# Four changes at the seams of a six-layer kernel: a norm's last tile, the order of a rotation, a buffer's filling and two weight loads

### What is the reference?

```python
# x (16, 64, 128), ctx_768 (16, 1601, 96), all float32
x = x + xattn0(layernorm(x), ctx_768)           # 8 heads of 64
x = x + attn0(layernorm(x))                     # 16 heads of 8, causal, rotated q and k
x = x + ffn0(layernorm(x))                      # 16 heads of 64 ("wide"), then 31 experts (top 3) + 1 shared, 128 hidden
x = x + xattn1(ctx_768, layernorm(x), mask)     # 2 heads of 64, context and latents as keys
x = x + attn1(layernorm(x))                     # 16 heads of 8, strided causal mask, biases, no rotation
x = x + ffn1(x)                                 # rms norm, 8 experts (top 2) + 1 shared, 512 hidden
# an expert layer, with e over the experts
h = act(einsum('td,edh->teh', flat, ew1) + eb1[None, :, :])
out = einsum('teo,te->to', einsum('teh,eho->teo', h, ew2) + eb2, gates)
```

### What does the change do?

The last tile's norm, turn and copy go to the end of the cross-attention's own block, in both cross-attentions, and in the second also fillers around them. In the rotated attention the keys are rotated and spread before the queries. In the second attention V is zeroed in the block before (V is now allocated ahead of it; `sq` and `qn` share the place of `probs`), and `both` is set at the end of the block and not at its start. The first experts' weights (4 of the first layer, 3 of the second) are loaded and split during the wide heads and the second attention. The hunks that only rename `sq[:]` and `qn[:]` are left out.

```diff
@@ -484,6 +484,7 @@
                 project.values(pe, 0, 1)
+                lead.turn(pe, 2, 7)
@@ -556,6 +557,8 @@
                 lead.copy(act, 1, 1)
+                lead.copy(act, 2, 7)
+                lead.copied.wait(act, 3)
@@ -620,6 +623,7 @@
                 by_pair(pool, pool_batch)
+                lead.root(pool, 1)
@@ -729,6 +733,8 @@
                 dve.wait_ge(x_steps, 1 + 8 * PAIRS)
+                lead.part(dve, 1)
+                lead.rows(dve, 1, 7, 8)
                 norm_steps.close(chain.n)
@@ -918,7 +924,8 @@
-def small_heads_stage(nc, m, name, mask_bf, wo, bo, eps, eps2, lead, project, gain=None, gain_col=None, angles=None):
+def small_heads_stage(nc, m, name, mask_bf, wo, bo, eps, eps2, lead, project, gain=None, gain_col=None, angles=None,
+                      ahead=None):
@@ -937,13 +944,18 @@
         by_cos, by_sin = sb("by_cos", [P, 2, BANK]), sb("by_sin", [P, 2, BANK])
-        last = len(lead.parts) - 1
         with nc.Block() as block:
+            if ahead is not None:
+                @block.sync
+                def _(sp):
+                    for i in range(ahead.unroll):
+                        ahead.load(sp, i, i)
+
             @block.tensor
...
                     for b in range(2):
-                        operands_ready.wait(pe, 4 * t + 2 * b + 2)
+                        operands_ready.wait(pe, 3 + b if t == 0 and project.rope else 4 * t + 2 * b + 2)
                         if t >= 1:
@@ -992,8 +1004,6 @@
                 def first_pairs_rotated():
-                    lead.turn(pe, 2, 7)
-                    lead.copied.wait(pe, 3)
                     project.product(pe, 0, 1, 4)
@@ -1008,8 +1018,6 @@
                 def first_pairs():
-                    lead.turn(pe, 2, 4)
-                    lead.copied.wait(pe, 3)
                     project.product(pe, 0, 1, 5)
@@ -1101,13 +1109,11 @@
                 if project.rope:
-                    lead.copy(act, 2, 7)
                     copy_values(0, 1)
...
                     copy_projected(1, 0, 1)
-                    lead.copy(act, 2, 4)
                     copy_projected(0, 1, 5)
@@ -1145,18 +1151,30 @@
                         copied.wait(pool, 2 if j == 0 else 4)
-                    if j == 0 and project.rope:
-                        own.wait(pool, 6)
                     if j == PAIRS and project.rope:
...
                         sm.scores_ready.wait(pool, j - 1)
+                    spread_queries(b, cols)
+                    spread_keys(b, cols)
+
+                def spread_queries(b, cols):
                     nc.gpsimd.tensor_tensor(q2[:, b], m.qT[:, cols].unsqueeze(1).broadcast_to([P, 2, S]),
...
                                             ).then_inc(operands_ready.sem, 1)
+
+                def spread_keys(b, cols):
                     nc.gpsimd.tensor_tensor(kb[:, b], m.kT[:, cols].unsqueeze(1).broadcast_to([P, HP, S]),
...
                                             ).then_inc(operands_ready.sem, 1)
+
+                def first_operands():
+                    own.wait(pool, 3)
+                    for b in range(2):
+                        spread_keys(b, slice(b * S, (b + 1) * S))
+                    own.wait(pool, 6)
+                    for b in range(2):
+                        spread_queries(b, slice(b * S, (b + 1) * S))
@@ -1175,13 +1193,14 @@
-                lead.root(pool, last)
-                project.set_values(pool)
-                if angles is not None:
-                    angles.set_rows(pool)
+                if project.rope:
+                    project.set_values(pool)
                 for t in range(PAIRS):
-                    for b in range(2):
-                        operands(2 * t + b)
+                    if t == 0 and project.rope:
+                        first_operands()
+                    else:
+                        for b in range(2):
+                            operands(2 * t + b)
                     if t in (1, 2) and project.rope:
@@ -1189,12 +1208,20 @@
                 for t in range(PAIRS - 3, PAIRS):
+                    if ahead is not None and t < PAIRS - 1:
+                        ahead.split(pool, t - PAIRS + 3, 0)
                     root(t)
...
                         gain_row(t - 1)
+                if ahead is not None:
+                    for i in range(2, ahead.unroll):
+                        ahead.split(pool, i, 0)
+                    ahead.weights_split.wait(pool, 2 * ahead.unroll)
                 if gain is not None:
...
                     gained.wait(pool, PAIRS)
+                if angles is not None:
+                    angles.set_rows(pool)
@@ -1241,7 +1268,7 @@
                 def add_first(n):
-                    own.wait(dve, 3 * n + 2)
+                    own.wait(dve, 5 - 3 * n)
                     V.tensor_tensor((m.qT, m.kT)[n][:, 0:BANK], by_cos[:, n], by_sin[:, n], ALU.add).then_inc(own.sem, 1)
@@ -1252,19 +1279,16 @@
-                lead.part(dve, last)
                 if project.rope:
-                    rotate(0, 0, (2, 3), 1)
-                    lead.rows(dve, last, 7, 8)
-                    add_first(0)
                     rotate(1, 0, (6, 0), 3)
                     add_first(1)
+                    rotate(0, 0, (2, 3), 1)
+                    add_first(0)
                     front(0)
...
                 else:
-                    lead.rows(dve, last, 7, 8)
                     add_bias(0, 2)
@@ -1444,7 +1468,7 @@
-def wide_heads_stage(nc, m, dram):
+def wide_heads_stage(nc, m, dram, ahead):
@@ -1475,6 +1499,8 @@
                     context.load(sp, i)
+                    if i < ahead.unroll:
+                        ahead.load(sp, i, i)
@@ -1765,6 +1793,7 @@
         s, probs = sb("s", [P, 2, ALL, P]), sb("probs", [P, 2, ALL, P])
+        sq, qn = probs[:, 0, 0:PAIRS, :], probs[:, 1, 0:PAIRS, :]
         tops, mx, mrow = sb("tops", [P, ALL // 2, P]), sb("mx", [P, P]), sb("mrow", [P, 1])
@@ -1872,7 +1901,9 @@
                         key_recips(j + 1)
-                for part in range(2):
+                lead.root(pool, 0)
+                project.set_values(pool)
+                for part in (1, 2):
                     lead.root(pool, part)
@@ -2017,6 +2048,9 @@
                             keys(pe, j + 2, p)
+                    if j == BATCHES:
+                        pe.wait_ge(k_squared, 4 * BATCHES)
+                        keep_busy(nc, m, 4, 9)
                     if j > 0:
@@ -2026,7 +2060,6 @@
                     if j == BATCHES:
-                        pe.wait_ge(k_squared, 4 * BATCHES)
                         lead.turn(pe, 0, 4)
@@ -2038,6 +2071,8 @@
                 project.values(pe, 0, 2)
+                keep_busy(nc, m, 3, 8)
+                lead.turn(pe, 2, 4)
@@ -2144,6 +2179,8 @@
                 copy_attn(act, PAIRS - 1)
+                lead.copy(act, 2, 4)
+                lead.copied.wait(act, 3)
@@ -2290,6 +2327,8 @@
                 dve.wait_ge(x_updated, PAIRS)
+                lead.part(dve, 2)
+                lead.rows(dve, 2, 7, 8)
                 norm_steps.close(chain.n)
@@ -2361,8 +2400,6 @@
             def _(sp):
-                for i in range(unroll):
-                    fl.load(sp, i, i)
                 for i in range(min(2, n_stats)):
@@ -2446,7 +2483,7 @@
                         up_made.wait(pool, chunks * (e - unroll + 1))
-                    fl.split(pool, e % unroll, e // unroll)
+                        fl.split(pool, e % unroll, e // unroll)
                     if e % 4 == 3 and 0 <= e // 4 - 2 < n_stats:
@@ -2683,23 +2720,24 @@
             m.AO = s0("AO", [P, PAIRS, D])
-            wide_heads_stage(nc, m, dram)
+            fl = FirstLayers(nc, m, m.scoped(c0, "e0"), 4, 1, dram["w1_0"], dram["w2_0"], dram["b1_0"])
+            wide_heads_stage(nc, m, dram, fl)
             norm_stage(nc, m, "n3", m.AO, m.Y, m.xT, "rms", 1e-5, gain=m.gain2)
-            fl = FirstLayers(nc, m, m.scoped(c0, "e0"), 4, 1, dram["w1_0"], dram["w2_0"], dram["b1_0"])
             experts_stage(nc, m, "e0", 32, 31, 3, m.wr0, m.br0, m.b2_0, True, [m.AO, m.Y], ACT.Gelu, fl, dram)
...
         led = ExitStack()
+        m.V = led.enter_context(nc.sbuf_tensor("V1", [P, PAIRS, HP, 34], F32))
         lead = LeadNorm(nc, m, m.scoped(led, "lead1"), ((0, 6), (6, 7), (7, 8)), 1e-5)
...
             l1_stage(nc, m, dram, lead, project)
-        c0, s0 = scope()
-        with led, c0:
-            m.qT, m.kT, m.V = s0("qT1", [P, ROWS]), s0("kT1", [P, ROWS]), s0("V1", [P, PAIRS, HP, 34])
-            small_heads_stage(nc, m, "a5", m.strided_bf, m.wo_e, m.bo_e, 1e-5, 1e-8, lead, project, gain_col=m.gain6)
-        c0, s0 = scope()
-        with c0:
-            fl = FirstLayers(nc, m, m.scoped(c0, "e1"), 3, 4, dram["w1_1"], dram["w2_1"], dram["b1_1"])
+        with led:
+            fl = FirstLayers(nc, m, m.scoped(led, "e1"), 3, 4, dram["w1_1"], dram["w2_1"], dram["b1_1"])
+            c0, s0 = scope()
+            with c0:
```

(12 more changed lines are left out.)

### Where does the old version spend its time?

The page is one execution under the profiler, slowest core; times in us unless marked ns, Lnnn a source line. Parts: engine busy times, 40 slices in busy tenths (PEclk is TensorE's granted clock), DMA queues, the critical chain, the costliest instruction groups (busy, mean ns, idle before and its releaser), DMA issues. The chain is left out here.

```text
span 1164.3 us, 20648 instructions
## 1 busy us (share of the span) xinstructions
PE 1077.6 (93%) x7103; PEld 848.8 (73%) x7103; DVE 786.9 (68%) x1910; ACT 567.4 (49%) x988; POOL 599.9 (52%) x507
## 2 busy tenths in 40 slices
PE   6999999999999989899977999889999968989998
PEld 4667777777777757556655998668989855759897
DVE  5466777777867868599955799778888865831112
ACT  3577776777677734344442333353434323533431
POOL 5375776677757646256761243485656514420110
PEclk9899999999999989999997999899999989989999
DMA  6134132113111000112102233433535200021110
GB/s 139 43 101 128 43 78 48 42 42 84 42 42 43 1 0 1 43 44 65 44 2 62 62 84 88 108 87 86 126 90 129 65 1 1 1 55 37 37 37 18
DMA packets 115857, 65.56 MB, mean 56 GB/s; under 512 B 91356, under 2 KB 110920, under 8 KB 115784
## 3 DMA queue, kind: packets, MB, share of 16 engines
q1 hardware_dynamic: 115784, 64.62, 23.0%
HBM read 63.86 MB, written 0.52 MB: 55 GB/s over the span
## 5 line engine op out<-in xcount | busy, mean ns | idle before, releaser
L562 POOL TENSOR_TENSOR l_probs_low<-l_probs,l_probs_high 128x512 fp32r<-128x512 f32 x96 | 128.6, 1340 | 132.3 <-ACT l_probs L519 132.2
L518 ACT ACTIVATE l_probs_high<-ps 128x512 fp32r<-128x512 f32 (+1 forms) x208 | 124.7, 600 | 85.6 <-PE ps L400 84.2
L2534 DVE SCALAR_TENSOR_TENSOR X<-ps,gates,X 128x128 f32<-128x128 f32 x328 | 88.4, 342 | 114.3 <-PE ps L2405 114.1
L634 DVE TENSOR_REDUCE l_mx<-ps 128x1 fp32r<-128x1602 f32 x64 | 116.8, 1825 | 67.7 <-PE ps L377 67.7
L2462 ACT ACTIVATE e_hid<-ps,e_b 128x1024 f32<-128x1024 f32 x68 | 75.9, 1116 | 124.9 <-PE ps L2395 124.9
L662 DVE TENSOR_TENSOR l_probs_low<-l_probs,l_probs_high 128x512 fp32r<-128x512 f32 (+1 forms) x112 | 118.8, 1065 | 17.6 <-ACT l_probs L519 17.3
L2405 PEld LDWEIGHTS ps<-e_w,e_hid 128*128 128x128 f32 x1088 | 125.4, 192 | 5.3 <-ACT e_hid L2462 1.9
L2405 PE MATMUL ps<-e_w,e_hid 128*128 128x128 f32 x1088 | 127.1, 276 | 0.9 <-issue 0.9
L519 ACT ACTIVATE l_probs<-ps 128x512 f32<-128x512 f32 (+1 forms) x208 | 123.8, 595 | 0.0
L1853 POOL TENSOR_TENSOR l_krec<-l_n,nhalf 128x26 f32<-128x26 f32 x16 | 71.6, 4476 | 65.2 <-DVE l_n L2161 65.1
L398 PE MATMUL ps<-l_u_high,l_ctxT_high 97*128 97x512 f32 (+1 forms) x208 | 90.2, 434 | 1.3 <-issue 0.8
(11 more groups left out here) (376 smaller groups left out, 2446.2 us busy)
## 6 DMA issues: line engine op xcount, KB each, us to landing
l_ctxT<-in_ctxT SPq DMA_DIRECT2D x32, 600.4 KB, 4.8
ctx_nat<-in_ctx SPq DMA_DIRECT2D x16, 576.0 KB
l_ctx<-in_ctx SPq DMA_DIRECT2D x16, 576.0 KB
wide_context<-in_ctx SPq DMA_DIRECT2D x9, 576.0 KB
e_w<-in_w SPq DMA_DIRECT2D x18, 256.0 KB, 3.1
e_w<-in_w SPq DMA_DIRECT2D x64, 64.0 KB, 1.9
e_context<-in_ctx SPq DMA_DIRECT2D x7, 576.0 KB
X<-in_x SPq DMA_DIRECT2D x1, 512.0 KB, 3.8
```

The lines of the kernel that those rows point to most:

```text
L518: nc.scalar.activation(ph[0:r, s, :], score, ACT.Exp).then_inc(probs_high, 1)
L562: return nc.gpsimd.tensor_tensor(out, x, high, ALU.subtract)
L634: nc.vector.tensor_reduce(mx[:, b, r:r + 1], ps[:, MAXB:MAXB + 4, :].rearrange("p c n -> p (c n)")[:, 0:CTX + 1], axis=AX.X, op=ALU.max).t ...
L2534: V.scalar_tensor_tensor(out=m.X[:, tile, :], in0=ps[:, bank + tile // 4, (tile % 4) * P:(tile % 4 + 1) * P], scalar=m.gates[:, tile, e:e ...
```

### What were the times without the change?

| what | value |
|---|---|
| median of 3 runs | 1172.64 us |
| the profiled execution: its time, its span | 1166.11 us, 1164.3 us |
| TensorE busy, mean granted clock | 1077.6 us (93%), 0.968 |
| VectorE, ScalarE, GpSimd busy | 786.9, 567.4, 599.9 us |
| last update of X in the first cross-attention ends; first VectorE work of the next block | 417.07; 419.35 us |
| the same at the second cross-attention | 966.78; 967.87 us |
| zeros into V, first attention (1.91 us); second (1.92 us) | begin at 420.62; 969.14 us |
| first weight load of the first and of the second expert layer issued | 626.56; 1031.33 us |
| granted clock from 1037.60 to 1043.00 us | 0.51 |
| one first-layer matmul of the second expert layer in the chain of waits, at 1038.29; at 1043.49 us | 0.43; 0.24 us |

### Did it help?

Faster: a run takes 0.94% less time than it did.

The changed kernel takes 1158.46 us (median of 7 runs, 1157.68 to 1164.22), the one before 1170.13 us in the runs beside it (7 runs, 1168.25 to 1173.28). The ratio is 0.9906 with a 95% interval of 0.9883 to 0.9930: faster by about 11 us, 8 to 14. The profiled execution took 1159.41 us.

What follows compares the result with a forecast made beforehand. The prediction took the chain at the four seams to bound the kernel there, with TensorE having nothing else to do. Its terms, 3.5 + 3.5 + 5.9 - 1.5 = 11.4 us, led from 1172.64 to about 1161 us, range 1154 to 1167.

Steps and rivals of the forecast that it cites:

- First attention, forecast 3.5 us less: Last tile normalised before the join; scores, then waiting for keys and queries, near 425.1 instead of 428.67: 3.5 us less.
- Second attention, forecast 3.5 us less by the norm's place: Norm and turn end near 969.3, two bias copies and one spread follow; scores near 972.5 instead of 976.02: 3.5 us less.
- Second expert layer, forecast 5.9 us less: First product no longer waits for split weights, 3.9 us less, and the clock falls less, some 2 us more.
- The wait for split weights: Second expert layer's first product started at 1037.53 though its rows were ready at 1033.66: 3.9 us less.
- The clock's part: Second expert layer: with a gap of only 0.4 us, most of the clock's fall goes too, some 2 us more.
- First expert layer, forecast 1.5 us lost: First products start 2 us earlier but wait longer at 637.1, and the clock may be low afterwards: 1.5 us lost.
- The dummy matmuls and GpSimd's extra splits fall into idle time: nothing.: Extra TensorE matmuls and GpSimd's extra weight splits were expected to run in idle time and change the time by nothing.
- The sum, 11.4 us: Whole kernel: both attentions' and the second expert layer's gains less the first expert layer's loss, 11.4 us less.
- the four terms: First attention 3.5 us, second attention 3.5, second expert layer 5.9 gained; first expert layer 1.5 lost.

### Why was the prediction right, and where it was not?

**Main cause.** The change is 11 us faster because TensorE stands less at three places and because its clock falls less often. In the profiled pair the way from the last update of X to the first scores is 3.2 us shorter at the first attention and 3.1 at the second, and the second expert layer 4.9, against 2.2 lost in the first expert layer; over the runs the median granted clock rose from 0.963 to 0.973. One piece was counted as nothing and cost the most when it was taken out: nine dummy matmuls ahead of the last batch's products with the values, in the second cross-attention. Without these nine alone the changed kernel took 0.9972 of the time before, where the whole change is 0.9906: 7.7 us, with 2.6 to 12.6 allowed by the ends of the intervals. With the norm alone put back it took 0.9918. Added singly to the kernel before no part stands out: the nine gave 0.9971, the weights 0.9969, the norm's place with its 8 dummy matmuls 0.9974, the early zeroing 0.9993. What the early zeroing or the second layer's weights are worth inside the whole change wasn't measured.

- **First attention, forecast 3.5 us less, measured 3.2.** From the last update of X to the first product of q and k it took 11.81 us and takes 8.63. The reason held: with the norm's place alone it took 8.75 us, with the norm put back 10.74, and 10.85 to 11.81 in five kernels with nothing changed there, so 2.1 to 3.2 us is what it gave. The last tile's rows began 4.09 us after the last update of X (421.16 us), behind the join and two products of the rotation on VectorE, and now begin 1.40 us after it (415.49), while TensorE still has products of the cross-attention's block. That GpSimd's zeros and spreads bound it afterwards held too (a wait of 2.87 us for them). But by the wide heads' first matmul 2.0 us of the 3.2 were left in the profiled pair.
- **Second attention, forecast 3.5 us less by the norm's place, measured 3.1, but for another reason.** With the norm put back where it was and all else changed, it took 6.34 us from the last update of X to the first scores, against 6.17 with the whole change and 9.24 before. Moving a chain of waits ahead of a join only swaps the two when nothing runs beside it. What shortened the seam is that the zeroing of V no longer runs beside the last tile's rows (VectorE 0.35 to 0.44 us, where it was 1.91), and that the clock was held by the nine dummy matmuls: both together, without the norm's move, gave 6.35 us; the zeroing alone 9.19, the dummy matmuls alone 9.51 (one profiled execution each). The norm's move alone gave 7.33. These are two ways to one gain, and they don't add.
- **Second expert layer, forecast 5.9 us less, measured 4.9.** The wait for split weights went as forecast (first product 2.38 us after the router's first matmul and not 6.14). The clock's part was set at 2 us and came to 1.1: although TensorE now stands 0.46 us there and not 4.22, the granted clock from 1031 to 1035 us was still 0.57. This is the draw of one execution. In two other kernels with these weights ahead (the weights alone; the change with the norm put back) the first products ran at full clock behind the same work, and the layer took 122.67 us and not 123.96: 6.1 less than the 128.81 before. In a third, the change without the nine, it took 125.13. So the 5.9 lies within what was measured, 3.7 to 6.1; what sets the clock there in one execution and not in another stays open.
- **First expert layer, forecast 1.5 us lost, measured 2.2.** That is by the third expert's first product, 15.49 us behind the router's first matmul and not 13.29; the whole layer took 2.6 more, and in two other kernels with these weights ahead that product came after 15.05 and 14.41 us, a loss of 1.8 and 1.1. The mechanism was right in each link: products 2 us early, the same wait for VectorE behind the gates, a longer stand, half clock behind it. Loading these weights late again brought the third expert's first product from 15.49 to 13.36 us behind the router; filling the stand with 16 dummy matmuls brought it to 13.00. This part of the change is a loss.
- **"The dummy matmuls and GpSimd's extra splits fall into idle time: nothing."** This is the step that failed, for the matmuls. They do fall into idle time, and that is their worth: they held the clock, and the 26 products behind the nine took 3.05 us in all six kernels that have them, and 5.83 in three of the five that haven't. GpSimd's splits did cost nothing: from the second attention's first scores to the router it took 55.37 us without them and 55.35 with them, and from the wide heads' first matmul to the first layer's router the median of five kernels with them and that of six without are both 138.5 us.
- **The sum, 11.4 us, hit the median by errors that cancel.** In the profiled pair the four terms are 3.2 + 3.1 + 4.9 - 2.2 = 9.0 us, and nothing of what the nine dummy matmuls gave is in it, as the kernel before had full clock behind that wait in this execution. They are the term that the sum left out, so that its hitting the median is luck in part. Stretches that the change doesn't touch moved by up to 3 us either way between two executions, as the clock fell at other places. Over the runs the median granted clock went from about 0.963 to 0.973. Of 53 runs of the kernel before, the ten at 0.959 or 0.960 have a median of 1172.2 us, the seven at 0.966 to 0.970 one of 1166.7; a straight line through all 53 gives 6.5 us for a hundredth of granted clock, so that for the rise from 0.963 to 0.973 some 6.5 of the 11 us go with the clock. This is an estimate from runs that vary together, and it counts as clock what the shorter stands saved by holding it.

The Trainium skill, "TensorE: Matmul & The Clock Gate", section "HAM oscillation — how this bites in real kernels", says that waits between short bursts (there for DMA) put the array back to half its clock again and again, and that the work behind each wait then pays. The trace agrees: in the first expert layer 16 products took 3.75 us behind a stand of 3.43 us and 2.05 us behind filled time. Shorter stands went either way: behind 2.92 us the same 26 products ran at full clock in two executions and at half in three.

The Trainium skill, "SBUF — State Buffer", section "Who interferes with whom", says that VectorE in some of its modes and GpSimd can't use their shared port pair at once, and that the second one is blocked until the first is done. The trace agrees: before, the last tile's rows began at 969.23 us and took 1.91, to 971.14, where GpSimd's zeroing ran from 969.14 to 971.06; without it beside them they took 0.35 us.

### What carries over to other kernels?

Read what stands behind a wait as well as the wait: a stand of 3.4 us or more on TensorE cost itself once here and then the next few microseconds at half clock. Matmuls whose result nobody reads, put into a stand, gave as much alone as moving the weights or the norm (0.9971 against 0.9969 and 0.9974), and without them the other moves together gave 0.9972 and not 0.9906. Work that ends earlier but then waits for the same later event gains nothing and can lose. Before counting a chain that is moved ahead of a join, ask what runs beside it: if nothing does, the join is only paid at the other end.

### What did the hardware show that was not expected?

- Two kernels stood the same 2.18 us in front of the same turn; behind it the granted clock was 1.00 in one and 0.51 in the other. Both are the kernel before with V of the second attention zeroed early, and they differ by nine dummy matmuls alone, some 12 us earlier, behind which the batch's 26 products took 3.05 us at full clock in the first; without them it was 5.83 us at half clock. The changed kernel with the norm put back, which has the nine too, stood 2.18 us there as well and had full clock. These are single executions, but they point one way: what TensorE did well before a stand goes into what the stand costs.
- At the places followed here (the last tile's turn and the first scores at the attentions, the starts of both expert layers, the last batch's products with the values) 18 stands of 3.4 to 5.0 us in nine kernels all had half clock behind them, at once or within about a microsecond (the two q products in 1.77 to 2.08 us and not 1.10). Of 19 stands of 2.2 to 3.0 us, five had full clock behind them and 14 half.
- The kernel before spreads by itself: its 53 runs beside the experiments took 1165.8 to 1175.26 us with granted clocks from 0.959 to 0.970, the longest at the lowest clocks. One profile of each kernel can miss a change of 5 us: the change without its nine fillers was profiled at 1162.13 us, while its median was 1165.74.
